# Second layer norm of a macaron block: half 0's variance ahead of half 1's residual on VectorE

### What does this kernel compute?

```python
x = x + 0.5 * ffn(layernorm(x))
x = x + attention(layernorm(x))      # 16 heads of 8, rope, softmax
x = x + 0.5 * ffn(layernorm(x))      # the stage whose start is changed

def ffn(x):                          # coupled over 3 cycles
    gf = global_net(x.mean(axis=1, keepdims=True))
    out = x
    for _ in range(3):
        tf = coupling_net(out)       # 128-128-64-32-1, GELU, sigmoid
        coupling = 0.1 + adaptive_range * (0.7 * gf + 0.3 * tf - 0.5) * 2.0
        out = out + coupling * twist(out)
    return out
```

### What does the change do?

VectorE handled both residuals and then both halves' moments. Now it handles residual 0, the moments of half 0, residual 1, the moments of half 1. The `dve.wait_ge` on `y2_done` stays ahead of each half's moments. No other queue is changed.

```diff
             for a in range(2):
                 keep_turned(a)
             for a in range(2):
                 residual(a)
-            for a in range(2):
                 dve.wait_ge(s("y2_done"), a + 1)
                 moments(2, a, xs[2])
             feed_forward(1)
```

### What does the profiler show before the change?

One profiled execution on the slowest core, in us unless ns is written; L12 is line 12 of the kernel. 1 busy time (PEld: TensorE's weight loads), 2 busy tenths in 40 slices (PEclk: granted clock), 3 DMA queues, 4 the chain that ended last, 5 costly groups with the idle time before them and its releaser, 6 DMA issues.

```text
span 105.8 us, 2206 instructions; the slowest of 8 cores (105.0 to 105.8 us)
## 1 busy us (share of the span) xinstructions
PE 98.2 (93%) x805; PEld 53.0 (50%) x805; DVE 80.5 (76%) x198; ACT 74.3 (70%) x168; POOL 44.0 (42%) x93
## 2 busy tenths in 40 slices
PE   5999999999969898999899999999999999999970
PEld 2397757678543424332223322131643898786740
DVE  5984695797859999998999879967630688594861
ACT  3546465664586779999999998989988721756630
POOL 6493299905089999910101010100000013689920
PEclk9999999999999999999999999999999999999999
DMA  1540000000000000000000000000000000000002
GB/s 53 142 149 0 0 6 3 0 0 0 0 12 0 0 0 0 0 0 6 0 0 0 0 0 0 6 0 0 0 0 6 0 0 3 6 0 0 0 14 85
DMA packets 1018, 1.30 MB, mean 12 GB/s; under 512 B 112, under 2 KB 880, under 8 KB 1008
## 3 DMA queue, kind: packets, MB, share of 16 engines
q1 hardware_dynamic: 720, 0.92, 2.8%
q10 hardware_dynamic: 288, 0.25, 0.9%
HBM read 0.91 MB, written 0.26 MB: 11 GB/s over the span
## 4 chain that ended last, share of the span: by engine, by line
PE 74%; DVE 11%; ACT 10%; issue 2%; POOL 1%; DVEq 0%; POOLq 0%
PE ps L829 15%; PE ps L1122 10%; DVE nmax L593 9%; PE ps L1110 7%; ACT probs L796 7%; PE ps L901 4%; PE ps L907 4%; PE ps L860 4%; PE ps L850 4%; PE ps L1088 4%; PE ps L1138 4%; PE ps L1059 3%; PE ps L912 3%; PE ps L1045 2%; PE ps L879 2%; PE ps L839 2%
## 5 line engine op out<-in xcount | busy, mean ns | idle before, releaser
L593 DVE TENSOR_REDUCE nmax<-ps 128x2 f32<-128x1024 f32 x32 | 37.4, 1216 | 3.3 <-PE ps L1088 3.2
L796 ACT ACTIVATE probs<-ps 128x512 f32<-128x512 f32 x62 | 32.6, 609 | 3.0 <-PE ps L1110 2.8
L829 PE MATMUL ps<-warm 128*128 128x128 bf16 (+1 forms) x171 | 24.4, 266 | 1.4 <-POOL warm L281 1.1
L1110 PE MATMUL ps<-qmst,qkst 64*128 64x512 bf16 x64 | 17.2, 381 | 0.5
L829 PEld LDWEIGHTS ps<-warm 128*128 128x128 bf16 x171 | 13.5, 105 | 7.2 <-issue 4.4
L1088 PE MATMUL ps<-qkst 64*128 64x512 bf16 x64 | 13.3, 382 | 0.8 <-DVE qkst L584 0.6
L295 POOL TENSOR_TENSOR rstd<-var,minus_half 128x2 f32<-128x2 f32 x6 | 4.3, 712 | 23.3 <-DVE var L406 23.1
L1122 PE MATMUL ps<-probs,vst 128*32 128x512 f32 x96 | 12.8, 604 | 0.1
L1110 PEld LDWEIGHTS ps<-qmst,qkst 64*128 64x128 bf16 x64 | 4.9, 93 | 13.4 <-ACT probs L796 10.1
L1059 PEld LDWEIGHTS ps<-ident_bf,tok 128*128 128x128 bf16 x96 | 5.5, 97 | 8.0 <-ACT probs L796 5.2
L382 POOL CAST tok<-nmax 128x8 bf16<-128x8 f32 x4 | 0.9, 218 | 20.7 <-DVE nmax L593 20.7
(11 more groups left out here) (139 smaller groups left out, 170.8 us busy)
## 6 DMA issues: line engine op xcount, KB each, us to landing
larges<-large SPq DMA_DIRECT2D x1, 384.0 KB, 2.9
out<-x SPq DMA_DIRECT2D x2, 128.0 KB, 1.7
smalls<-small SPq DMA_DIRECT2D x1, 132.0 KB, 4.3
x<-x ACTq DMA_DIRECT2D x1, 128.0 KB, 2.9
x<-x SPq DMA_DIRECT2D x1, 128.0 KB, 2.7
smalls<-small ACTq DMA_DIRECT2D x1, 113.5 KB, 4.5
```

Source lines behind the costliest of these rows:

```text
L593: nc.vector.tensor_reduce(nmax[:, p, lt], ps[:, bank:bank + 2, :], AX_X, ALU.max, negate=True).then_inc(s("s_used"), 1)
L796: nc.scalar.activation(probs[:, of % SLOTS, S * at:S * at + S], ps[:, bank, :], ACT.Exp, scale=SCALE)\
L829: nc.tensor.matmul(ps[:, bank, 0:columns], warm[:, 0:P], warm[:, 0:columns], start=True, stop=True)
L1110: last = nc.tensor.matmul(ps[:, bank, :], qkst[rows, p, 1, P * at:P * at + P], qmst[rows, p, :], start=True, stop=True)
```

### What were the times without the change?

| | us |
|---|---|
| median of 3 runs | 108.07 (107.6 to 109.52) |
| the profiled execution's own time | 107.92 |
| its span, slowest core | 105.8 |
| spans of all cores | 105.0 to 105.8 |
| TensorE matmul busy | 98.2 (93%) |
| VectorE busy | 80.5 (76%) |
| ScalarE busy | 74.3 (70%) |
| GpSimd busy | 44.0 (42%) |

### Faster or slower?

The edit cost 0.58% of the run time.

| | us |
|---|---|
| before, median of 12 runs | 107.95 |
| changed kernel, lowest | 108.30 |
| changed kernel, profiled execution | 108.36, slowest core's span 106.2, all cores 105.6 to 106.2 |
| ratio changed / before | 1.0058, 95% interval 1.0033 to 1.0083 |

The ratio is about 0.63 us (0.0058 x 107.95), or 108.6 us. The plain median of the changed kernel's 12 runs is 109.43 us, because in some executions of either kernel a few cores run longer; the ratio leaves those out, and where a profiled execution was such a one, only the length of the stage is read from it.

A forecast was written before the change was run, and what follows sets the result against it. TensorE and VectorE were taken to run without a gap, the chain of waits lying on TensorE alone from 82.96 to 92.5 us. The sum 0.86 - 0.05 = 0.8 us, against 108.07, gave 108.9 us, range 108.2 to 109.5.

The forecast's parts named there:

- the start of the sum: The time of the kernel before the change, 108.07 us, to which the forecast added its 0.8 us.
- The delay of half 1's residual: On VectorE, half 1's residual stands behind half 0's statistics, aggregate and variance, so it ends 0.86 us later, near 86.8 us.
- The slack at the transposes: On TensorE, half 1's transposes started 0.05 us behind half 1's residual; this was subtracted from the 0.86 us delay.
- What half 0 gains is used nowhere: Half 0's variance and GpSimd's rstd come 0.35 us earlier, but only the mean products need rstd, and TensorE's queue holds them.
- their share: TensorE's short warm products (0.3 to 0.5 us) give back little, standing in the same queue ahead of the awaited work.
- The rival for over 2%: TensorE's gap of about 0.8 us at 86 us costs its full clock, another 1.5 us or more: about 110.6 us.
- The rival for faster: Half 0's earlier rstd counts and TensorE hides the delay in its warm products: about 107.8 us.

### Why was the prediction right, and what it had mis-sized?

The main cause of the slowdown: VectorE's earlier work for half 0 delays half 1's residual by 0.83 us, and on TensorE's one queue half 1's transposes stand in front of half 0's own first products, so half 0 is held up by half 1. With half 0's products put ahead of those transposes, the same change of VectorE's order cost 0.06 us (18.44 to 18.50 us from residual 0, VectorE's addition for half 0, to the start of its last results); in the kernel as it was it cost 0.64 us (18.08 to 18.72, medians of the eight cores), which is the measured 0.58% (0.63 us of 107.95). ScalarE's first GELU of half 0 went from 3.65 to 4.30 us after residual 0 by the change, and started at 3.71 us with half 0's products put ahead.

That pair leaves one thing open: with half 0's products ahead, half 1's transposes start 2.05 us after residual 0 whatever VectorE's order, so half 1 is not late by that path either, and no run shows what its lateness alone would cost. An estimate from rows is that it would have cost little. In the changed kernel, on core 0, ScalarE's copy of half 1's transposes ended at 86.85 us (86.46 + 0.39), and four first products took 0.71 us where they stood alone (in the kernel with half 0's put ahead), so half 1's could have ended near 87.6; half 1's `rstd`, which its `z` needs as well, ended at 87.71 (87.01 + 0.70), and counted from residual 0 it started only 0.08 us later than before (2.84 against 2.76).

```profile
86.46 0.39 ACT L650 ACTIVATE xT<-ps 128x256 f32<-128x256 f32 x1 [0.84 <-PE ps L838]
...
87.01 0.70 POOL L295 TENSOR_TENSOR rstd<-var,minus_half 128x2 f32<-128x2 f32 x1 [0.63 <-DVE var L406]
```

- The forecast was 108.9 us in 108.2 to 109.5 and within 2%. The ratio 1.0058 (1.0033 to 1.0083) puts the kernel at 108.6 us. Direction and the path of the delay were right; the size forecast, 0.8 us, was about 0.16 too large, and one step was wrong. The rest of the distance from 108.9 to 108.6 is the start of the sum: 108.07 us, the median of three runs, where 12 runs gave 107.95.
- The delay of half 1's residual. It was forecast as 0.86 us, the time from the start of half 0's statistics to the start of half 1's. Half 1's residual used to end 0.93 us after the start of residual 0 and now ends 1.76 us after it (85.51 + 0.42 - 84.17 on core 0), so 0.83 us. Right within 0.03.
- The slack at the transposes. The forecast subtracted the 0.05 us between the end of half 1's residual and the start of its transposes, as if it were slack. It was none: the transposes start 0.05 us behind the residual after the change as well (85.93 and 85.98 us). It is the time of the hand-over from VectorE to TensorE. That the subtraction brought the sum nearer to the measured 0.64 us was luck.
- "What half 0 gains is used nowhere." This step failed. The forecast said that half 0's earlier `rstd` was needed only by the mean products (the products of `rstd` and the residual) and that these are held by TensorE's queue. In fact both of its readers had waited for it: the mean products, and VectorE's scaling into `z`, which the forecast left out and which TensorE's transposes of `z` wait for. Half 0's earlier variance was worth 0.18 us, hidden in TensorE's row of work. The two fences below are from core 0 (start us, busy us), with PEld for TensorE's weight loads, first before the change and then after it:

```profile
85.42 0.20 PEld L839 LDWEIGHTS ps<-ident,x 128*128 128x128 f32 x2
...
86.32 0.70 POOL L295 TENSOR_TENSOR rstd<-var,minus_half 128x2 f32<-128x2 f32 x1 [18.69 <-DVE var L406]
...
86.82 0.21 PEld L829 LDWEIGHTS ps<-warm 128*128 128x128 bf16 x2
...
87.06 0.61 DVE L428 TENSOR_SCALAR z<-ps,rstd 128x128 f32<-128x128 f32 x2
87.07 0.52 PEld L879 LDWEIGHTS ps<-rstd,x 128*128 128x128 f32 x4
...
87.46 0.40 PEld L850 LDWEIGHTS ps<-ident,z 128*128 128x128 f32 x2
```

```profile
85.23 0.38 ACT L650 ACTIVATE xT<-ps 128x256 f32<-128x256 f32 x1 [1.80 <-PE ps L838]
...
85.68 0.70 POOL L295 TENSOR_TENSOR rstd<-var,minus_half 128x2 f32<-128x2 f32 x1 [18.31 <-DVE var L406]
...
85.98 0.20 PEld L838 LDWEIGHTS ps<-ident,x 128*128 128x128 f32 x2 [0.85 <-DVE x L624]
...
86.48 0.97 PEld L859 LDWEIGHTS ps<-centered,xT 128*128 128x128 f32 x8
...
87.09 1.27 DVE L428 TENSOR_SCALAR z<-ps,rstd 128x128 f32<-128x128 f32 x4 [0.15 <-PE ps L859]
...
87.37 0.21 PEld L828 LDWEIGHTS ps<-warm 128*128 128x128 bf16 x2
...
87.54 0.53 PEld L878 LDWEIGHTS ps<-rstd,x 128*128 128x128 f32 x4
...
87.91 0.28 PEld L849 LDWEIGHTS ps<-ident,z 128*128 128x128 f32 x2
```

- From the loads of the warm products to those of the mean products it was 0.25 us before and 0.17 after. Before, GpSimd's rstd of half 0 ended at 87.02 us on this core and the mean products began at 87.07, 0.05 us behind it, the same hand-over time as at the transposes: they waited for it, and so did `z`, which began at 87.06. After, rstd ended at 86.38; the queue alone set the start of the mean products, and `z` waited for the first products instead. The loads for the transposes of z took 0.40 us before, stretched by the wait for half 0's second tile of z (it was done at 87.67, 87.06 + 0.61), and 0.28 after; from them to the first GELU it was 0.63 us and is 0.56. With two steps of 0.01 to 0.02 that makes 0.18 us. I had read the two starts as set by the queue, because TensorE's busy time showed no gap; the ends of matmuls in the profile are modelled and covered these short waits, and the weight loads show them. The rows that the forecast was made from held a sign of it too: `rstd` ended at 87.59 us (86.89 + 0.70), and the mean products began at 87.64.
- The sum with the measured terms is 0.83 - 0.18 = 0.65 us. The same 0.19 us came back whatever was put ahead of half 1's residual: with half 0's statistics alone, with its statistics, aggregate and variance, and with two statistics more, half 1's transposes started 0.34, 0.82 and 1.21 us later, and the last results 0.15, 0.63 and 1.02 us later. So past the hidden waits the delay is lost one for one, and the warm products gave nothing back; the forecast had put their share at little.
- The rival for over 2%, a lower clock after TensorE's gap of 0.67 us, did not occur: the granted clock was 1.00 from 84 to 104 us on core 4, the slowest, and the extra 0.65 us was all there when the first GELU of half 0 began (3.65 to 4.30 us) and did not grow after it. No run here shows the 1.5 us or more that the forecast put on a lost clock, and its 108.9 and 1.5 make 110.4 us, not the 110.6 it gave.
- The rival for faster, an earlier rstd that counts, was the hidden 0.18 us: real, but smaller than the delay.

The Trainium skill, "PSUM — Partial Sum Buffer", section "Engine vs sequencer instructions", says that matmuls start and complete in program order and that the queues of ScalarE, VectorE and GpSimd are strictly first in, first out. The traces agree: half 0's products, ready to go once ScalarE's copy ended at 85.61 us (85.23 + 0.38, core 0), were not loaded until 86.48, behind half 1's transposes at 85.98; where half 0's products were put ahead of these transposes, they were loaded 1.50 us after residual 0 instead of 2.31.

### What carries over to other kernels?

Before an operation is moved earlier on one engine, look up what the one it pushes back releases, and what stands behind that in the next engine's queue: here half 1's residual held up half 0's work, and 0.83 us of delay outweighed 0.18 us of gain. When such an order is wanted, look at both queues, and price the second order too: TensorE's order that freed half 0 cost 0.36 us by itself, probably because it put half 1's products late. A row of busy time without gaps doesn't show that an engine waits for nothing; compare the starts of the small weight loads between it with the ends of what they read.

### What was not expected of the hardware?

In these rows, neighbours on VectorE cost less than their busy times when the second didn't need the first. Two statistics of 0.48 us put ahead of the residual moved it by 0.39 us, for the residual started 0.09 us before they had ended (86.10 against 85.71 + 0.48), while an aggregate that read its statistics started 0.03 us after their end (85.15 against 84.63 + 0.49). With the statistics alone ahead, the residual again started 0.09 us before they had ended (85.24 against 84.84 + 0.49), which accounts for a delay of the transposes of 0.34 us where 0.43 was expected. The Trainium skill, "VectorE: DVE Perf Modes", section "The DRAIN you can't avoid", says that the next operation does not start until the pipe is empty, but that a next one that is not held starts earlier. The trace agrees with the second part: the independent one started 0.09 us before the end of the one ahead.

The stage itself repeats to 0.02 us over eight cores, while its start on the cores of one execution differed by up to 0.9 us (84.11 to 85.00). A change inside it could be read from one profile far more sharply than from the times of whole runs, whose intervals were 0.3 to 0.8 us wide.
